# Moving each x load, the extra array, each residual and each result in two transfers by columns

## What was changed

Each of these transfers is issued as two over the same rows, cut in the columns: an x load at column 1408 of 2816, the extra array at 1200 of 2400, a residual and a result at 1024 of 2048. The first eight units of x, the loads of the units in FRONT and the stores of the last unit stay as they are. Both halves add to the semaphore that the whole transfer had, and the waits on it ask for the sum.

```diff
--- before.py
+++ after.py
@@ -70,6 +70,7 @@
 FRONT_PIECES = 3
 BEHIND = ((), (), (), (0,), (1, 2, 3, 4))
 BANKS_C, BANKS_HW = 3, 4
+X_CUT = PT // 2
 assert TILES == sum(WIDTHS) and max(WIDTHS) * OWN + N1 - OWN <= 512 and SHORT == [4, 9] and PT == 22 * P
 
 
@@ -81,6 +82,9 @@
 FILL = CIN * UNITS * len(SHORT) * P
 LE = (ONLY * H * W - PADS * UNITS * PT - FILL) // (P // 2)
 NA, NB, NE = 256, 128, LE // RE // 2
+E_CUTS = (0, LE // 2, LE)
+R_CUTS = (0, CHUNK // 2, CHUNK)
+PARTS = len(R_CUTS) - 1
 assert 2 * (P // 2) * NE * RE == ONLY * H * W - PADS * UNITS * PT - FILL and KC + 2 * PADS < P
 
 O_H, O_W = 0, 2 * ROWS
@@ -247,6 +251,18 @@
         def hw_count(b, n, j):
             return (b * STRIPS + n) * RANGES + j + 1
 
+        def x_cuts(v):
+
+            if v < UNITS:
+                return (PIECE_AT[PART[v][-1]] * P, PT)
+            if v >= RING and v % UNITS in FRONT:
+                return (PRODUCT0[FRONT_RANGES] * P, PT)
+            return (0, X_CUT, PT)
+
+        def x_count(v):
+
+            return 16 * sum(len(x_cuts(w)) - 1 for w in range(v % RING, v + 1, RING))
+
         block = ctx.enter_context(nc.Block())
 
         @block.sync
@@ -255,8 +271,9 @@
                 if v >= RING:
 
                     sp.wait_ge(c_done, c_count(*divmod(v - RING, UNITS), RANGES - 1))
-                at = PRODUCT0[FRONT_RANGES] * P if v >= RING and v % UNITS in FRONT else 0
-                sp.dma_start(x_ring[v % RING][:, at:], x[v // UNITS, v % UNITS, :, at:]).then_inc(x_loaded[v % RING], 16)
+                cuts = x_cuts(v)
+                for a, c in zip(cuts, cuts[1:]):
+                    sp.dma_start(x_ring[v % RING][:, a:c], x[v // UNITS, v % UNITS, :, a:c]).then_inc(x_loaded[v % RING], 16)
 
             def load_front(v):
 
@@ -269,14 +286,16 @@
                 if b >= 1:
 
                     sp.wait_ge(extra_used, b)
-                sp.dma_start(x_extra[:, :], extra[b]).then_inc(extra_loaded, 16)
+                for a, c in zip(E_CUTS, E_CUTS[1:]):
+                    sp.dma_start(x_extra[:, a:c], extra[b, :, a:c]).then_inc(extra_loaded, 16)
 
             def load_resid(v):
                 s = v % RS
                 if v >= RS:
 
-                    sp.wait_ge(stored[s], 16 * (v // RS))
-                sp.dma_start(resid[s][:, :], resid_in[v // UNITS, v % UNITS]).then_inc(resid_loaded[s], 16)
+                    sp.wait_ge(stored[s], 16 * PARTS * (v // RS))
+                for a, c in zip(R_CUTS, R_CUTS[1:]):
+                    sp.dma_start(resid[s][:, a:c], resid_in[v // UNITS, v % UNITS, :, a:c]).then_inc(resid_loaded[s], 16)
 
             for v in range(UNITS):
 
@@ -344,9 +363,10 @@
             for v in range(ALL - 1):
 
                 pool.wait_ge(added, RANGES * (v + 1))
-                pool.dma_start(out[v // UNITS, v % UNITS], resid[v % RS][:, :]).then_inc(stored[v % RS], 16)
+                for a, c in zip(R_CUTS, R_CUTS[1:]):
+                    pool.dma_start(out[v // UNITS, v % UNITS, :, a:c], resid[v % RS][:, a:c]).then_inc(stored[v % RS], 16)
             for s in range(RS):
-                pool.wait_ge(stored[s], 16 * ((ALL - 1 - s + RS - 1) // RS))
+                pool.wait_ge(stored[s], 16 * PARTS * ((ALL - 1 - s + RS - 1) // RS))
 
         @block.tensor
         def _(pe):
@@ -376,7 +396,7 @@
                 if j == 0:
                     if b and k in FRONT:
                         pe.wait_ge(front_loaded[k], 16 * b)
-                    pe.wait_ge(x_loaded[v % RING], 16 * (v // RING + 1))
+                    pe.wait_ge(x_loaded[v % RING], x_count(v))
                     if k == 0:
                         pe.wait_ge(mc_ready, b + 1)
                 g = c_count(b, k, j) - 1
@@ -537,7 +557,7 @@
                 if v >= UNITS and u in FRONT and piece == 0:
                     dve.wait_ge(front_loaded[u], 16 * (v // UNITS))
                 if piece == (FRONT_PIECES if v >= UNITS and u in FRONT else (parts or [0])[-1]):
-                    dve.wait_ge(x_loaded[v % RING], 16 * (v // RING + 1))
+                    dve.wait_ge(x_loaded[v % RING], x_count(v))
                 if piece == 1:
 
                     short = tiles[:, :].rearrange("p (q n) -> p q n", n=P)[:, SHORT[0]:SHORT[1] + 1:SHORT[1] - SHORT[0], :]
@@ -547,7 +567,7 @@
                     ins.then_inc(recorded, 1)
 
             def extra_stats(b):
-                dve.wait_ge(extra_loaded, 16 * (b + 1))
+                dve.wait_ge(extra_loaded, 16 * PARTS * (b + 1))
                 for n in range(RE):
                     ins = record(RA + RB + n, x_extra[:, n * 2 * NE:(n + 1) * 2 * NE])
                 ins.then_inc(extra_used, 1)
@@ -644,7 +664,7 @@
             def add_range(b, n, j):
                 v = b * UNITS + n
                 if j == 0:
-                    dve.wait_ge(resid_loaded[v % RS], 16 * (v // RS + 1))
+                    dve.wait_ge(resid_loaded[v % RS], 16 * PARTS * (v // RS + 1))
                 g = hw_count(b, n, j) - 1
 
                 dve.wait_ge(hw_done, g + 1)
```

## What the kernel has to compute

```python
x = jax.random.normal(key, (4, 256, 256, 256), dtype=jnp.float32)   # B, H, W, C
h = DB4                                                             # 8 taps

def _recon_axis(s, w, h0, h1, axis):
    L = h0.shape[0]
    P = (L - 2) // 2 + 1
    x = jnp.moveaxis(jnp.stack([s, w]), axis + 1, -1)
    x = jnp.concatenate([x[..., x.shape[-1] - P:], x], axis=-1)[..., 1:]
    up = jnp.stack([jnp.zeros_like(x), x], axis=-1).reshape(x.shape[:-1] + (-1,))
    up = jnp.pad(up, [(0, 0)] * (up.ndim - 1) + [(0, 1)])
    return jnp.moveaxis(_corr_valid(up[0], h0) + _corr_valid(up[1], h1), -1, axis)

def _L0_conv_ref(x, h):
    h0, h1 = h[::-1], sign * h
    out = x
    for axis in range(1, x.ndim):
        s, w = jnp.split(out, 2, axis=axis)
        out = _recon_axis(s, w, h0, h1, axis)
    return out

def _gn(v, G=32, eps=1e-5):
    g = v.reshape(B_, H_, W_, G, C_ // G)
    m = jnp.mean(g, axis=(1, 2, 4), keepdims=True)
    s = jnp.var(g, axis=(1, 2, 4), keepdims=True)
    return ((g - m) / jnp.sqrt(s + eps)).reshape(v.shape)

return x + _L0_conv_ref(_gn(x), h)
```

## The kernel as it stood

| quantity | value |
|---|---|
| time, median of 3 runs | 420.86 us (419.28 to 426.76) |
| span of the profiled execution, slowest core | 422.1 us |
| spans of the 8 cores | 413.9 to 422.1 us |
| busy: PE, PEld, DVE, ACT, POOL | 85%, 83%, 58%, 46%, 5% |
| the chain that ended last: PE, SyncE's queue, issue, DMA, DVE | 79%, 7%, 5%, 4%, 3% |
| DMA packets, bytes, mean rate | 17922, 119.47 MB, 283 GB/s |

### Profiler output for the unedited kernel

The page is one execution under the profiler, slowest core; times in us unless marked ns, Lnnn a source line. Parts: engine busy times, 40 slices in busy tenths (PEclk is TensorE's granted clock), DMA queues, the critical chain, the costliest instruction groups (busy, mean ns, idle before and its releaser), DMA issues.

```text
span 422.1 us, 14790 instructions; the slowest of 8 cores (413.9 to 422.1 us)
## 1 busy us (share of the span) xinstructions
PE 360.7 (85%) x6116; PEld 348.7 (83%) x6116; DVE 243.2 (58%) x535; ACT 196.2 (46%) x376; POOL 20.3 (5%) x42
## 2 busy tenths in 40 slices
PE   0000999999998989989999988999988989999996
PEld 0000988999998989989889987999988889999996
DVE  2788647997563519976555429876565412333343
ACT  0010066444445595433437694244437496554561
POOL 0000300000000000000000000000000000000000
PEclk9999999999998999999999999999999999999999
DMA  7999999999999979999999999999996473666525
GB/s 203 323 333 340 314 326 332 323 321 344 279 318 317 309 261 297 339 351 300 326 296 263 331 288 304 331 326 324 333 321 223 127 269 116 236 227 235 209 104 200
DMA packets 17922, 119.47 MB, mean 283 GB/s; under 512 B 2496, under 2 KB 3008, under 8 KB 6976
## 3 DMA queue, kind: packets, MB, share of 16 engines
q1 hardware_dynamic: 13392, 86.01, 66.4%
q0 software_dynamic: 4464, 32.51, 18.9%
HBM read 84.95 MB, written 33.55 MB: 281 GB/s over the span
## 4 chain that ended last, share of the span: by engine, by line
PE 79%; SPq 7%; issue 5%; DMA 4%; DVE 3%; ACT 1%; POOL 1%; DVEq 0%; ACTq 0%; POOLq 0%
PE ps_hw L416 51%; PE ps_c L393 27%; DMA masks_sb<-masks 4%; SPq L286 3%; DVE records L526 2%; SPq L288 2%; ACT z L479 1%; SPq L293 1%; PE ps_stat L355 0%; SPq L294 0%; POOL taps_sb L329 0%; DVE resid L657 0%; DVE z L640 0%; PE ps_stat L370 0%; POOL taps_sb L326 0%
## 5 line engine op out<-in xcount | busy, mean ns | idle before, releaser
L416 PE MATMUL ps_hw<-m_hw,z 128*64 128x112 f32 (+1 forms) x3212 | 241.4, 266 | 9.2 <-issue 8.7
L416 PEld LDWEIGHTS ps_hw<-m_hw,z 128*64 128x64 f32 (+1 forms) x3212 | 224.3, 153 | 15.5 <-issue 10.8
L479 ACT ACTIVATE z<-ps_c 64x448 f32<-64x448 f32 (+1 forms) x310 | 157.1, 507 | 156.2 <-PE ps_c L393 152.3
L657 DVE TENSOR_TENSOR resid<-ps_hw,resid 128x496 f32<-128x496 f32 (+2 forms) x160 | 99.2, 620 | 147.3 <-PE ps_hw L416 145.4
L393 PE MATMUL ps_c<-mc_full,x_ring 115*64 115x96 f32 x2816 | 142.4, 247 | 6.9 <-issue 3.7
L393 PEld LDWEIGHTS ps_c<-mc_full,x_ring 115*64 115x64 f32 x2816 | 129.9, 137 | 11.7 <-issue 10.4
L526 DVE BATCH_NORM_STATS2 records<-x_ring 128x6 f32<-128x512 f32 (+1 forms) x192 | 113.8, 636 | 11.0 <-DMA x_ring<-x 10.8
L347 POOL DMA_DIRECT2D out<-resid x31 | 16.7, 537 | 346.4 <-DVE resid L661 346.4
L355 PE MATMUL ps_stat<-shares,ones 128*128 128x18 f32 (+1 forms) x16 | 3.3, 290 | 29.8 <-DVE shares L568 29.8
L355 PEld LDWEIGHTS ps_stat<-shares,ones 128*128 128x128 f32 x16 | 2.8, 222 | 30.3 <-issue 29.8
L424 PE MATMUL ps_hw<-ones 128*128 128x128 f32 x64 | 10.5, 341 | 10.8 <-DVE records L526 10.8
(11 more groups left out here) (27 smaller groups left out, 23.9 us busy)
## 6 DMA issues: line engine op xcount, KB each, us to landing
resid<-resid_in SPq DMA_DIRECT2D x32, 1024.0 KB, 15.6
out<-resid POOLq DMA_DIRECT2D x31, 1024.0 KB, 11.6
x_ring<-x SPq DMA_DIRECT2D x18, 1408.0 KB, 12.9
x_ring<-x SPq DMA_DIRECT2D x6, 896.0 KB, 11.0
x_ring<-x SPq DMA_DIRECT2D x8, 640.0 KB, 20.0
x_extra<-extra SPq DMA_DIRECT2D x4, 1200.0 KB, 19.1
x_ring<-x SPq DMA_DIRECT2D x6, 768.0 KB, 18.6
x_ring<-x SPq DMA_DIRECT2D x8, 512.0 KB, 17.4
```

The costliest lines, as they stand in the source:

```text
L416: mm = nc.tensor.matmul(ps_hw[g % BANKS_HW][at:at + step, i * OWN:i * OWN + N1], z[:, FIRST[j] + i, at:at + step], m_hw[:, (n + 1) % 2, :] ...
L479: ins = nc.scalar.activation(to[:, :, q, :], src[q * 64:q * 64 + 64, 0:n * CO].rearrange("p (n c) -> p n c", c=CO), ACT.Copy)
L657: ins = nc.vector.tensor_tensor(r, src[:, 0:size], r, ALU.add)
```

## On the chip

The edit cost 2.4% of the run time.

With the change the kernel took 431.79 us (median of 4 runs, 430.34 to 433.33) against 422.7 us for the kernel before beside it (419.28 to 426.76). The ratio is 1.0236, 95% interval 1.0187 to 1.0285: slower, and the interval leaves open whether by more or less than 2%. In the profiled executions the spans of the 8 cores went from 413.9-422.1 us to 422.0-430.5 us.

What follows compares the result with a forecast made beforehand. The prediction took TensorE to bound the steady part, with the DMA engines almost always busy beside it. It summed 420.9 us + 0.5 for the opening + about 0.6 for contention to 422 us, range 417 to 433 us.

Steps and rivals of the forecast that it cites:

- That the kernel is bound by TensorE, with the DMA engines full beside it: Steady part: last-ending chain 79% PE with no listed DMA wait; DMA engines 99% busy in nearly every slice, about 320 GB/s.
- That half rows cost about half, since the opening moves rows of 5 to 6 KB at 323 to 340 GB/s: Loads and stores: half-row packets take about half of 0.335 us (load queue) or 0.286 us (store queue), judged from the first eight units.
- That later landings cost almost nothing, about 0.6 us, and the opening 0.5 us: Residuals and x landing later: almost nothing, about 0.6 us for contention; half extra load ahead of the opening's constants: perhaps 0.5 us.
- the first term: Residuals and x landing a little later cost almost nothing on the path; about 0.6 us added for more contention.
- The slack of more than 30 us between a residual's issue and its use: Residual loads: more than 30 us between issue and use, against a median landing of 15.6 us, so later landing costs almost nothing.
- the 10.8 us of waits that it read: VectorE's waits for x total 10.8 us, mostly in the opening, so x landing later costs almost nothing.
- The 10880 packets that the cuts add: The 85 transfers become 170; a packet for each row adds 85 x 128 = 10880 packets to 17922.
- The way to the other side, a fixed cost of some 50 ns of each packet and 438 us: Added packets cost 34 us more engine time; VectorE waits for x, about half shows: 438 us; slower by over 2%: 0.20.
- The likeliest time, 422 us, and a chance of 0.20 for slower by over 2%: Whole kernel: 422 us, range 417 to 433; faster by over 2% 0.06, within 2% 0.74, slower by over 2% 0.20.

## Afterwards

### Why the prediction was right in its range and wrong in its reason

**The main cause.** The change made the kernel 2.4% slower (431.79 us against 422.7 us, ratio 1.0236) because each half, cut by columns, touches HBM in pieces of half a row with as long a gap between them; beside the other traffic the DMA engines moved the same bytes more slowly. With the same two transfers, the same sizes and the same 30163 packets, but each half laid out as one contiguous block in HBM, the kernel took 420.29 us, a ratio of 0.994 (0.991 to 0.998) to the kernel before. Between the two stands 1.0236 / 0.9942 = 1.030 (give or take 0.006), more than the whole loss, so the new layout may bring something of its own. With the old layout kept and each cut moved to column 128, so that the gap behind the long piece is only 512 B, it took 426.24 us, a ratio of 1.007, which puts the price of the long gaps at about 1.7%. The time that packets took on the two main queues, per DMA engine, tells it too (mean of the 8 cores): 355 us before, 373 us with the change, 359 us with the halves contiguous and also with the cut at column 128.

**How it reaches the end.** Between 60 and 320 us the DMA engines were 94 to 100% busy before and 99 to 100% after, so transfers that take longer land later. At one place a load of x landed 22 us after it was issued; VectorE had stood idle for it for 6.2 us, and TensorE then for 2.5 us until VectorE's next addition had freed a bank. In all VectorE waited for x 35.2 us in place of 18.2 us and for residuals 5.6 us in place of 1.0 us (mean of 8 cores). The path is shown there, but these sums do not measure the loss: with only x and the extra array cut VectorE waited 34.1 us for x at a ratio of 1.007, and in the fastest kernel, at 0.986, 26.9 us. The loss is shared: with only residuals and results cut the ratio was 1.018, and VectorE still waited 35.7 us for loads of x that were not cut.

Point by point:

- *That the kernel is bound by TensorE, with the DMA engines full beside it:* right, and the second half of it was the one that mattered. In the slowest core TensorE's busy time went from 360.7 to 363.5 us, the span from 422.1 to 430.5 us: two thirds of what was added is idle time.
- *That half rows cost about half, since the opening moves rows of 5 to 6 KB at 323 to 340 GB/s:* this is the step that failed. Half rows by themselves do cost about half (359 us of queue time with all of them contiguous, 4 more than before). But the prediction carried a rate from a stretch without stores to one in which x, residuals and results run together, and it looked at the length of the rows alone, not at where in HBM they lie. The opening's pieces leave gaps too, and no run moves them without, so what gaps cost there is not known.
- *That later landings cost almost nothing, about 0.6 us, and the opening 0.5 us:* the first term was mis-sized. The whole came to 9 us in place of 1.1 us. The slack of more than 30 us between a residual's issue and its use is misread: from the fifth residual on, the trace of the kernel before has 11 to 27 us from the issue to the store of the unit before, which its first addition follows, with 15.6 us to land. The lines show one, issued at 99.17 us and first added to at 120.03 us. For x it counted no slack, though VectorE's statistics stood idle for it, and the 10.8 us of waits that it read are those of one of the best cores: the 8 cores had 10.2 to 29.0 us. The opening did stay as it was (GpSimd waited 46.0 us for the constants, 46.2 us before).

```profile
99.17 0.33 SPq L279 DMA_DIRECT2D resid<-resid_in  x1
...
120.03 0.68 DVE L657 TENSOR_TENSOR resid<-ps_hw,resid 128x496 f32<-128x496 f32 x1 [3.50 <-PE ps_hw L416]
```

- *The 10880 packets that the cuts add:* 12240 were measured, as each new transfer also has 16 completions. It did not matter, since the packets were not what cost.
- *The way to the other side, a fixed cost of some 50 ns of each packet and 438 us:* the waits it named came, but for another reason, and no run shows such a cost. 12240 more packets without the gaps gave 420.29 us, and 10880 more in single transfers 417.02 us (0.986). A theory of 26 ns a packet, made after the result, fell in the same way. It had passed two tests before: its quarter and three quarters of the loss were met within 0.1% by the runs with only x and the extra array cut and with only residuals and results cut, because every cut added packets, a transfer and a gap at once.
- *The likeliest time, 422 us, and a chance of 0.20 for slower by over 2%:* the measured 431.79 us lies in the range of 417 to 433 us, close to its end. Its ratio of 1.0236 (1.0187 to 1.0285) is on the side that got a fifth, though the interval reaches below 2%. That the time fell into the range was luck: the width of the range covered a cost that the prediction had argued away.

**The transfers.** Two contiguous halves took 420.29 us, the same pieces in one transfer 417.02 us (0.994 against 0.986), which would put the price of twice the transfers at about 0.8%. The one transfer also gathers from two blocks of HBM at once, so the 0.8% is a rough size and not an isolated one. The cut at column 128, with as many transfers as the change, fits it: ratio 1.007.

The Trainium skill, "DMA: Bandwidth & Descriptors", section "Rules for kernel authors", asks for 128 partitions and at least 1 MiB per DMA for the best bandwidth; the 0.8% for transfers of half that size agrees in direction. The Trainium skill, "DMA: Bandwidth & Descriptors", section "Latency and other measured facts", has large HBM row pitches (2 to 8 MiB) lowering the rate, with a cause it calls an inference. The pitches here are 8, 9.4 and 11 KB, far from those, and the 1.7 to 3% measured here speak only of them.

**What stays open.** Why the gaps cost in HBM is not shown. In the contiguous layout the pitch of the pieces changed too (for a residual from 8 to 4 KB). The cut at column 128 kept the pitch and lost little, but it changed the lengths of the pieces as well, so gap, pitch and length are not fully told apart: between 1.7 and 3% is what can be put on the pieces with long gaps. Nor is it shown why one transfer of gathered half rows was 1.4% faster than the kernel before. The cut by partitions reads contiguous blocks with long rows and still took 457.32 us (1.072), so contiguous in HBM is not enough by itself: that cut fills 64 partitions at a time, and this wasn't separated further.

### What to carry to other kernels

When a transfer is split, look at what each part touches at both ends: here a column split of a contiguous block cost 2.4%, most of it through its gaps in HBM, and a layout on the host that makes each part contiguous took that back. Full DMA engines are a warning even where the chain of waits names TensorE, and the slack of a buffer is to be read in the trace, from the issue of its load to its earliest reader. Runs in proportion to how much of a change is made don't tell which of its side effects acts; hold the counts fixed and change one property.

### What the runs showed of the hardware beyond what was expected

- Two transfers of 64 partitions each in place of one of 128 took 7.2% more time (457.32 us), with 7.6% more packets. The Trainium skill, "DMA: Bandwidth & Descriptors", section "Rules for kernel authors", advises against two transfers to disjoint partition halves, as both use the same engines; by that rule nothing is won, and the trace shows a loss: 416 us of queue time in the slowest core against 360 us. Why is not known.
- GpSimd's store queue packed short pieces. With all transfers cut in four its 124 stores had 9920 packets (lines below), which is 124 x 16 completions and 31 x 256 packets of 4 KB: the rows of 2 KB went in pairs. The load queue from SyncE did not pack: its 36720 packets are the 13392 of before and 54 x 3 x 144 more, 128 rows and 16 completions for each added transfer.

```profile
q1 hardware_dynamic: 36720, 86.02, 65.1%
q0 software_dynamic: 9920, 32.51, 22.8%
```
